# Attention and mixture of experts: six batches routed in one group, two computed by every expert

## The diff under test

The second group goes: batches 0 to 5 are one routed group of 31 tiles, and batches 6 and 7 are both dense. The list of every engine is a new one, made by a program that orders the stages and that now counts indirect transfers as load on the DMA engines. The unread products stand in other places, 56 in place of 74. The lists are cut here to what stands around the first tiles and at the end.

```diff
--- before.py
+++ after.py
@@ -48,9 +48,9 @@
 
 WARM = 18
 FILL = {
-    ('k', 0, 0): 6, ('xT', 2, 0): 17, ('k', 2, 0): 7, ('mT', 0, 2): 11, ('mT', 0, 3): 2,
-    ('x2T', 4, 0): 5, ('PV', 6, 6): 3, ('B', 7, 10): 1, ('td', 0, 13): 5, ('tg', 0, 15): 1,
-    ('td', 1, 5): 7, ('dd', 7, 0): 6, ('dd', 7, 7): 3,
+    ('q', 0, 0): 9, ('xT', 1, 0): 1, ('k', 1, 0): 14, ('A', 0, 0): 2, ('A', 0, 8): 1,
+    ('B', 0, 2): 2, ('B', 3, 9): 1, ('cu', 4, 0): 7, ('A', 7, 8): 9, ('dg', 7, 0): 2,
+    ('dd', 7, 6): 8,
 }
 
 
@@ -62,9 +62,9 @@
 
 
 
-GROUPS = ((0, 1, 2, 3, 4), (5, 6))
-
-DENSE = (7,)
+GROUPS = ((0, 1, 2, 3, 4, 5),)
+
+DENSE = (6, 7)
 TOP = 2
 TILES = [TOP * S * len(g) // P + NE - 1 for g in GROUPS]
 MOST = max(len(g) for g in GROUPS)
...
 SP_ORDER = (
...
-    "zr0 zf0 tr0.0-3 gx0.0-6 ys0.0 gx0.7 ys0.1 gx0.8-9 ys0.2 gx0.10-11 ys0.3 mX7 ys0.4 gx0.12 ys0.5 mL7 ys0.6-7 "
...
-    "gx0.13 ys0.8 gx0.14 zr1 zf1 gx0.15-16 tr1.0 gx0.17 tr1.1 ys0.9-10 gx0.18-19 ys0.11-14 gx0.20-23 ys0.15-16 "
...
-    "ys1.10 dx3 ys1.11-13 dx4 ys1.14 dx5 dx6 dx7"
...
+    "zr0 zf0 mX7 tr0.0-3 mL7 gx0.0-7 ys0.0 gx0.8 ys0.1-2 gx0.9 ys0.3 gx0.10-11 ys0.4 gx0.12 ys0.5-6 gx0.13 ys0.7 "
...
+    "gx0.23-24 ys0.16-17 gx0.25-26 ys0.18-19 gx0.27 ys0.20 gx0.28 ys0.21 gx0.29 ys0.22-23 gx0.30 ys0.24-30 dx0 "
+    "dx1 dx2 dx3 dx4 dx5 dx6 dx7"
...
 POOL_ORDER = (
...
-    "os6.2-7 ms7 res5 res6 mb5 rw5 sc5.0-1 rw6 os7.0-1 sc5.2-3 sc6.0 os7.2 sc6.1-3 os7.3-6 gb0.0-3 gb1.0-3 gb2.0 "
-    "os7.7 gb2.1-3 gb3.0-3 res7 gb4.0-3 gb5.0-3 gb6.0-3"
...
+    "sc3.2-3 sc4.0 res5 sc4.1-3 ms7 os6.0-1 rw5 sc5.0-2 os6.2 sc5.3 os6.3-7 os7.0-1 res6 os7.2-7 res7 gb0.0-3 "
+    "gb1.0-3 gb2.0-3 gb3.0-3 gb4.0-3 gb5.0-3"
...
 DVE_ORDER = (
...
-    "top4 o6.0-1 sr4 ad4 am7.4 tab0 o6.2-3 ga0 am7.5-7 o6.4-5 am7.8-9 o6.6 am7.10 o6.7 am7.11-14 oS5 ta0.0 am7.15 "
...
-    "ta1.9-10 res7 cb2 ta1.11-12 cb3 ta1.13-14 top7 cb4 da7.0 sr7 da7.1 we7 dc7.0 da7.2 dc7.1 da7.3-4 dc7.2-3 cb5 "
-    "da7.5 dc7.4 da7.6 cb6 da7.7 dc7.5-7"
...
+    "ad5 sr5 o6.1 tab0 o6.2-3 ga0 o6.4-7 o7.0 oS6 o7.1 ta0.0-1 res6 ta0.2-3 o7.2 ta0.4-14 o7.3-5 ta0.15 o7.6 "
...
+    "ta0.30 dc6.0 da6.1-2 dc6.1 da6.3-4 dc6.2-3 da6.5 cb0 dc6.4-5 da6.6 cb1 da6.7 dc6.6 da7.0 cb2 da7.1 dc6.7 "
+    "dc7.0 da7.2 cb3 da7.3 dc7.1-2 da7.4 cb4 da7.5 dc7.3-5 cb5 da7.6-7 dc7.6-7"
...
 PE_ORDER = (
...
-    "PV5.6@5 x2T4@1 PV5.7@7 B6.4@0 rt4@4 B6.5@3 PV6.0@5 PV6.1@2 PV6.2@1 B6.6@7 B6.7@6 cu4@0 A7.4@3 B6.8@4 A7.5@5 "
-    "PV6.3@2 B6.9@7 B6.10@6 A7.6@0 A7.7@4 B6.11@3 PV6.4@7 PV6.5@6 tr0.0 B6.12@3 B6.13@1 tr0.1 tr0.2 PV6.6@2 "
-    "B6.14@3 B6.15@1 A7.8@5 A7.9@0 A7.10@4 tr0.3 PV6.7@7 tr0.4 A7.11@3 A7.12@1 A7.13@6 tx0.0@5 tx0.1@0 A7.14@2 "
-    "oT5@4 tg0.0@7 oT6@3 tg0.1@1 A7.15@5 tT0.0@0 tx0.2@6 tx0.3@2 wo5@4 td0.0@7 tT0.1@0 tg0.2@5 tg0.3@6 td0.1@1 "
...
-    "td0.15@1 td0.16@0 tT0.17@3 tT0.18@5 tg0.19@7 tg0.20@6 tx0.21@1 tx0.22@0 td0.17@3 td0.18@5 tT0.19@7 tT0.20@1 "
...
-    "tT1.1@7 PV7.7@5 td1.1@2 tT1.2@1 tg1.3@3 td1.2@4 tx1.5@6 tg1.4@7 tT1.3@0 tx1.6@2 tg1.5@5 td1.3@1 tT1.4@4 "
...
-    "tg1.12@1 tx1.13@6 tx1.14@5 td1.10@4 tT1.11@7 tg1.13@0 tT1.12@2 x2T7@6 tg1.14@3 td1.11@5 rt7@1 tT1.13@4 "
-    "td1.12@7 dg7.0@2 tT1.14@0 td1.13@6 dg7.1@5 td1.14@3 dd7.0@4 dg7.2@7 dg7.3@1 dd7.1@6 dg7.4@0 dd7.2@2 dd7.3@3 "
-    "dg7.5@5 dg7.6@4 dd7.4@7 dg7.7@6 dd7.5@1 dd7.6@0 dd7.7@2"
...
+    "A6.8@4 A6.9@5 A6.10@0 A6.11@6 PV5.7@7 A6.12@1 A6.13@3 A6.14@4 A6.15@5 x2T4@0 cu3@6 A7.0@7 A7.1@1 rt4@3 "
+    "A7.2@2 A7.3@0 oT5@6 A7.4@4 cu4@5 mT6@7 wo5@3 A7.5@6 A7.6@5 A7.7@7 A7.8@1 A7.9@2 A7.10@0 A7.11@3 A7.12@4 "
+    "A7.13@6 x2T5@5 B6.0@7 B6.1@1 B6.2@2 A7.14@0 rt5@3 B6.3@4 B6.4@5 B6.5@6 A7.15@7 PV6.0@1 B6.6@2 B6.7@0 cu5@4 "
+    "PV6.1@5 PV6.2@6 mT7@3 PV6.3@7 B6.8@2 B6.9@0 B6.10@1 B6.11@4 B6.12@5 PV6.4@3 B6.13@2 tr0.0 tr0.1 B6.14@0 "
+    "B6.15@1 PV6.5@4 PV6.6@5 PV6.7@6 tr0.2 tr0.3 tr0.4 tr0.5 B7.0@2 B7.1@7 B7.2@0 B7.3@1 PV7.0@3 oT6@4 tx0.0@5 "
+    "tx0.1@6 PV7.1@2 tg0.0@7 tg0.1@0 tx0.2@1 tx0.3@3 tT0.0@5 wo6@6 tg0.2@4 td0.0@2 tx0.4@7 tT0.1@1 B7.4@0 B7.5@3 "
...
+    "rt6@2 td0.24@4 tT0.25@3 tg0.26@1 tg0.27@5 rt7@6 tT0.26@0 tx0.28@7 tx0.29@4 td0.25@3 td0.26@2 tT0.27@1 "
...
+    "tg0.28@5 tg0.29@0 tx0.30@7 td0.27@4 dg6.0@3 tT0.28@2 tT0.29@1 tg0.30@6 td0.28@7 td0.29@5 dd6.0@4 tT0.30@0 "
+    "dg6.1@2 td0.30@1 dg6.2@3 dd6.1@7 dg6.3@6 dg6.4@5 dd6.2@0 dd6.3@4 dg6.5@1 dg6.6@2 dd6.4@3 dd6.5@7 dg6.7@6 "
+    "dg7.0@5 dd6.6@0 dg7.1@4 dd6.7@1 dd7.0@3 dg7.2@7 dg7.3@2 dd7.1@6 dd7.2@0 dg7.4@5 dd7.3@4 dg7.5@1 dd7.4@3 "
+    "dg7.6@7 dd7.5@2 dg7.7@6 dd7.6@0 dd7.7@5"
...
```

## What the kernel has to compute

```python
x = x + attn(layernorm(x))          # 16 heads of 16; scores soft-maxed within each block of 32 keys, causal by block
x = x + ffn(layernorm(x))

# ffn, T tokens
logits = hs @ router_gate.T                             # 8 experts
probs = softmax(logits)
topk_scores, topk_idx = top_k(probs, 2)
topk_scores = topk_scores / sum(topk_scores)
# for each token t and each of its two experts e:
gate, up = (hs[t] @ expert_gate_up[e]) split even/odd   # 256 -> 2 x 128
h = up * silu(gate)
out[t] += topk_score * (h @ expert_down[e])             # 128 -> 256
```

## Baseline

| | before |
|---|---|
| time, median of 3 runs (lowest to highest) | 385.9 us (382.93 to 386.7) |
| the profiled execution: its time, its span | 386.66 us, 384.7 us |
| TensorE busy, granted clock | 356.6 us (93%), 0.973 |
| VectorE, GpSimd, ScalarE busy | 257.9, 214.2, 177.2 us |
| share of the chain that ended last: TensorE, GpSimd, VectorE, issue, DMA | 65%, 11%, 7%, 7%, 5% |

### One profiled run, no edit

One profiled execution on the slowest core, in us unless ns is written; L12 is line 12 of the kernel. 1 busy time (PEld: TensorE's weight loads), 2 busy tenths in 40 slices (PEclk: granted clock), 3 DMA queues, 4 the chain that ended last, 5 costly groups with the idle time before them and its releaser, 6 DMA issues.

```text
span 384.7 us, 9660 instructions
## 1 busy us (share of the span) xinstructions
PE 356.6 (93%) x3024; PEld 319.9 (83%) x3024; DVE 257.9 (67%) x752; ACT 177.2 (46%) x433; POOL 214.2 (56%) x468
## 2 busy tenths in 40 slices
PE   3999999999999999999999979999989997689994
PEld 3868699999999999999998969888858896377782
DVE  4629988887567966988767696647814342437767
ACT  4462663654454544454545421586446643245210
POOL 5342378667877658478688886311831037735160
PEclk9999999999999999999999995999999999599999
DMA  8476999866640393681553141243563435564341
GB/s 247 85 187 184 218 273 236 164 160 184 146 79 3 118 168 79 120 167 66 83 120 103 57 165 43 71 131 117 178 193 98 164 111 151 153 192 139 101 114 72
DMA packets 45553, 52.29 MB, mean 136 GB/s; under 512 B 5016, under 2 KB 38552, under 8 KB 45336
## 3 DMA queue, kind: packets, MB, share of 16 engines
q1 hardware_dynamic: 42528, 43.55, 45.2%
q0 software_dynamic: 2688, 7.34, 6.3%
q10 hardware_dynamic: 288, 0.79, 0.9%
HBM read 30.36 MB, written 21.30 MB: 134 GB/s over the span
## 4 chain that ended last, share of the span: by engine, by line
PE 65%; POOL 11%; DVE 7%; issue 7%; DMA 5%; SPq 3%; another core or an unknown queue 1%; ACT 1%; DVEq 0%; POOLq 0%; ACTq 0%
PE bank L1199 16%; PE bank L1073 9%; PE bank L1274 8%; PE bank L1286 4%; PE bank L1156 3%; PE bank L1186 3%; PE bank L1245 2%; PE bank L1125 2%; PE bank L1265 2%; POOL fold L756 2%; PE bank L1189 2%; PE bank L1111 2%; PE bank L1217 2%; PE bank L1119 2%; PE bank L1159 2%
## 5 line engine op out<-in xcount | busy, mean ns | idle before, releaser
L1199 PE MATMUL bank<-VB,PT 128*128 128x68 f32 x768 | 96.1, 279 | 2.4 <-ACT PT L673 2.4
L1199 PEld LDWEIGHTS bank<-VB,PT 128*128 128x128 f32 x768 | 91.8, 195 | 3.2 <-ACT PT L673 1.8
L673 ACT ACTIVATE PT<-bank 128x384 f32<-128x384 f32 x128 | 57.1, 490 | 66.5 <-PE bank L1189 54.0
L871 DVE TENSOR_REDUCE nmax<-bank 128x12 f32<-128x384 f32 x128 | 64.7, 551 | 10.4 <-PE bank L1159 10.2
L756 POOL TENSOR_TENSOR fold<-oblk 128x128 f32<-128x128 f32 x64 | 29.3, 457 | 46.2 <-DVE oblk L881 41.4
L1274 PE MATMUL bank<-wgu_sb,xgt 128*128 x168 | 43.8, 391 | 3.4 <-issue 3.2
L881 DVE TENSOR_TENSOR oblk<-bank,linv 128x384 f32<-128x384 f32 x64 | 35.7, 557 | 3.8 <-POOL o_sb L765 1.6
L1047 DVE SCALAR_TENSOR_TENSOR gs<-th,bank 128x128 f32<-128x128 f32 x42 | 12.0, 285 | 39.0 <-ACT th L693 27.2
L878 DVE RECIPROCAL linv<-bank 128x24 f32<-128x24 f32 x64 | 19.4, 304 | 27.7 <-PE bank L1199 26.9
L1156 PE MATMUL bank<-KS,QS 96*128 96x256 bf16 x128 | 36.1, 282 | 1.6 <-DMA KS<-parts_d 0.7
L805 POOL DMA_INDIRECT raw<-ys_d,back_i x28 | 27.3, 974 | 18.0 <-issue 8.3
(11 more groups left out here) (173 smaller groups left out, 873.6 us busy)
## 6 DMA issues: line engine op xcount, KB each, us to landing
parts_d<-parts SPq DMA_DIRECT2D x14, 384.0 KB, 3.1
KS<-parts_d SPq DMA_DIRECT2D x42, 128.0 KB, 5.2
xg<-xs_d SPq DMA_DIRECT2D x42, 128.0 KB
ys_d<-y_all SPq DMA_DIRECT2D x42, 128.0 KB
QS<-parts_d SPq DMA_DIRECT2D x7, 384.0 KB, 5.2
xs_d<-zeros SPq DMA_DIRECT2D x18, 128.0 KB, 6.0
x_all<-x SPq DMA_DIRECT2D x8, 256.0 KB, 5.6
wgu_sb<-wgu SPq DMA_DIRECT2D x8, 256.0 KB, 7.7
```

Of the source, the lines that this page charges most:

```text
L673: nc.scalar.activation(PT[u % NPT][:, k % 2, :], bank[BANK["B", b, k]][:, 0:SC], ACT.Exp, scale=SCALE)\
L871: nc.vector.tensor_reduce(nmax[b % 2][:, 0:NC_, k], bank[BANK["A", b, k]][:, 0:SC] .rearrange("p (c s) -> p c s", s=BS), AX.X, ALU.max, ne ...
L1199: last = pe.matmul(o[:, at:at + PW], PT[u % NPT][:, n, src:src + P], v[:, t, 2 * k + n, :], start=True, stop=True)
```

## Timing with the edit

Change in run time: +1.3%.

| | after |
|---|---|
| time, median of 10 runs (lowest to highest) | 389.54 us (388.32 to 393.41) |
| the kernel before, run beside it, median of 10 | 385.27 us (382.93 to 386.85) |
| ratio, with its 95% interval | 1.0134 (1.0093 to 1.0174) |
| the profiled execution: its time, its span | 390.53 us, 388.7 us |
| TensorE busy, granted clock | 360.6 us (93%), 0.951 |

The account below looks back on a forecast made before the run. The prediction took TensorE to bound the kernel where the change acts. From 385.9 us it added 2.8 us of products and took off 8.8 us of wait, about 380; predicted 380.0 us, range 371.0 to 389.5 us.

Parts of the forecast that it names:

- the gain of 8.8 us: Loss from 324 to 338 us, where TensorE was busy 8.26 of 14 us at clock 0.63; forecast to go.
- second seam: The second group's start, placed at 324 to 338 us; with one group its 8.8 us of loss was to vanish.
- 24 gathers could hide under 41 us of dense experts: Behind the last tile, GpSimd's 24 gathers run beside 16 dense experts; the dense products still set the end.
- The wait in front of the first tile: Seam at 224 to 240 us, TensorE busy 13.8 of 16 us at clock 0.74; claimed to stay.
- The forecast's way to the slower side: First tile also needs batch 5 routed and scattered; first seam grows 12 us, time 392 us; slower by over 1%: 0.17.
- The prices: TensorE: two tiles' gate and up products 1.73 us, load transposes 0.44, down products 0.86; dense expert 1.73 plus 0.86.
- 2.8 us more: TensorE's products: eleven tiles fewer save 17.9 us, eight more dense experts add 20.7 us.
- 18 unread products fewer count as nothing: The 18 unread products removed were counted as no saving, since they stand in waits.

## Review

### Why the prediction was wrong

The forecast was 380 us, with a range up to 389.5, and faster; the kernel took 389.54 us, 1.3% more than before.

The changed kernel is slower because TensorE loses 14.2 us more in two stretches ahead of the first tiles, 7.1 us in the attention (120 to 165 us) and 7.1 us up to the first tiles (205 to 275 us), for which the forecast had put nothing. And the gain of 8.8 us that was to make it faster was not the change's to have: from 275 us on the loss fell only from 20.0 to 14.2 us.

The step that failed first is the one by which a loss of 8.8 us between 324 and 338 us was the price of starting the second group and, with one group, "there is no second seam". The place was misread: the second group's first gate and up products stand at 309.96 us, and those of seven of its tiles were done before the loss began. What its start did cost is at most the 2.0 us lost from 275 to 318 us, where its table is loaded, and these did go. The 8.8 us were the price of the gathers: with only the gathers and their adds taken out of the kernel before, second group and all, TensorE was busy 27.81 of the 28 us from 318 to 346 us at a clock of 1.00. The change keeps 24 of the 28 gathers and moves them from the tiles to the dense experts; there 10.5 us are lost between 318 and 375 us, where 13.0 were lost before. Without gathers the dense experts ran in 46.3 us instead of 56.4. The row gave the size of the loss and not its owner, and GpSimd's timeline over the same stretch, with 16 gathers from 319.1 to 340.8 us, would have named it.

The sentence that 24 gathers could hide under 41 us of dense experts failed with it. There was room for them, but they do not only take their own time: with nothing waiting for them, an unbroken run of 24 gathers stretched the dense experts from 46.3 to 67.5 us.

The wait in front of the first tile was to stay as it was. The stretch from 205 to 275 us lost 16.1 us instead of 9.0. The forecast's way to the slower side, a wait there that grows by 12 us at a low clock to 392 us, pointed the right way, with 7.1 us in place of 12; of these 5.6 are low clock, with 17 us at 0.50 from 245.2 to 262.3 us. Its mechanism is what the chain of waits shows: the table of the tiles, for which TensorE waits 2.45 us, hangs on the router products of batch 5 at 231.5 us, the sixth batch of the group. No run tried a group of five in the new order.

The forecast looked only at what the grouping moves and left the attention stages, which are the same work, at nothing without a reason. But the order of all lists is new, and from 120 to 165 us nothing was lost before and 7.1 us after: the scatters of batch 0 come 40 us later, the norm of batch 2 waits for them on ScalarE, and TensorE waits 1.9 us for the exponentials behind it and runs at 0.50 from 149.6 to 156.5 us. The grouping and the order were not parted by a run; that the wait is one of the order is read from the trace. That the two stretches make the changed kernel slower, whatever the gathers do, is borne out without them: with gathers and adds left out of both, the two stretches lost 20.1 us in the changed kernel and 6.5 in the kernel before, in one profiled execution each. The kernel before then took 0.956 of its full time (0.949 to 0.963), and the changed one 0.976 of the time of the kernel before, in a single run (377.43 us against 386.62); as ten runs of the changed kernel spread over 1.3%, the size of this difference is uncertain.

With 62 more unread products ahead of the waits the changed kernel came to 1.0018 of the kernel before, so that the low clock accounts for some 1.2% that can be bought back, at 13.4 us of work.

The prices were right: 1.73, 0.44 and 0.86 us for two tiles, 2.59 us for a dense expert, and hence 2.8 us more for 11 tiles fewer and eight experts more. That 18 unread products fewer count as nothing was a small miss, since at 0.216 us each they are 3.9 us of TensorE's time. Together the two say 1.1 us less work; the stretches say 5 to 6 less. Without gathers the two terms come out: TensorE's busy time, each moment times its granted clock, is 345.3 us for the kernel before and 344.0 for the changed one, 1.3 less. With its gathers the kernel before measures 348.0 by the same list of products, so that most of the rest is no work that went, but lies in what the records count as busy beside gathers; why they do stays open.

### What to carry to other kernels

A stall has an owner, and it need not be the stage that stands there: before a loss is credited to a change, look at what every other engine does in the same stretch, GpSimd's transfers too, and count products against the list to see which stage it is. Break long runs of indirect transfers into short bursts, or replace them by plain loads where the addresses are known, as soon as matrix products with a reader on another engine run beside them. Here that freed the dense experts, but with VectorE's adds of the gathered rows behind them the whole kernel was no faster (393.38 and 392.82 us, against 390.47 before), so the end needs a look as well. A new order of the lists is a change of its own everywhere, and wants a look at every stretch where TensorE was full before.

### What the runs showed of the hardware

An unbroken run of indirect gathers from GpSimd, 128 rows of 1 KB each at 1.25 us, delays what other engines see of TensorE: in the changed kernel ScalarE started 8.4 and 9.2 us after the recorded ends of two products that it waited for. With 24 gathers in a row these were 12.7 and 20.3 us, and the dense experts lost 21.2 us (67.5 against 46.3, one execution each). It began after six gathers in the kernel before (ScalarE at 326.22 us, 1.5 us behind a recorded end) and after seven to nine in the changed one. In bursts of four, some 7.5 us apart, the loss was nothing, and plain loads of the same 3.1 MB by SyncE cost nothing either (both 46.3 us). Whether the products are late or only their signals, and what holds them, no run shows; that two of ScalarE's reads in the changed kernel followed each other at once at 361.63 us, though the second product is 1.73 us of work behind the first and their records end 3.8 us apart, speaks for the signals. What in the gathers does it, GpSimd's issuing, the indirect addresses or the queue, no run parts.

The Trainium skill, page "SBUF — State Buffer", section "Who interferes with whom", says that a DMA never contends with a compute engine. The plain loads and the short bursts agree with it, at 46.3 us with and without them. Beside an unbroken run of gathers TensorE's readers were late all the same; whether that is contention between DMA and an engine or something in GpSimd's issuing, no run shows.

In the changed kernel TensorE waited 2.45 us from 243.2 us on. Half a microsecond before the end of this wait, at 245.2 us, the granted clock fell to 0.50, 1.2 of 2.4 GHz, and stayed there to 262.3 us, though TensorE was busy throughout from 247 us on (stretch, length, busy us of TensorE, its weight loads, VectorE, ScalarE and GpSimd, clock, DMA share, GB/s):

```profile
245.00:247.00 2.00, 1.32 (x10) 1.22 (x10) 1.86 (x6) 0.55 (x2) 1.82 (x5) 0.55 0.87 281
247.00:258.00 11.00, 11.00 (x59) 10.68 (x59) 3.81 (x11) 2.39 (x5) 8.07 (x22) 0.50 0.32 94
```
